# A transformer block in one pipeline: a written-out prologue for the first pair, and weight rounding moved into two attention steps

## The chip, the cores and the metric

The kernel runs on one core of a Trainium2 chip. The metric is the device time of the whole program in microseconds (us); lower is better. The time before is 1756.65 us, the median of three runs (1755.38 to 1760.77).

## The reference, cut to what matters

```python
mod = (silu(c) @ wmod).reshape(4, 6, 1, 256)        # c: 4 x 256; six rows for each batch
h = layernorm(x) * (1 + ca) + sa                    # x: 4 x 1024 x 256, float32
q, k, v = h @ Wq, h @ Wk, h @ Wv                    # 16 heads of 64
q, k, v = (t.reshape(16, 4, 1024, 64) for t in (q, k, v))  # straight from (4,1024,16,64): rows mix
out = softmax(causal(q @ k.T / 8)) @ v
x = x + ga * (out @ proj_w.T + proj_b)
h = layernorm(x) * (1 + cb) + sb
# fp4(): blocks of 16, scale = max|x|/6, values rounded to 0 .5 1 1.5 2 3 4 6
z = silu(fp4(h) @ fp4(w_gate).T) * (fp4(h) @ fp4(w_up).T)   # 704 wide
x = x + gb * (fp4(z) @ fp4(w_down).T)
```

## The kernel before

The reshape of q, k and v makes each 128 rows of a batch carry two complete attention problems (g = 0 and 1) of 1024 positions and 64 channels. So the work is 32 **pairs**, each of 128 rows, and nothing passes from one pair to another but the weights and the modulation rows. `Pair(half, c)` names one; `p + 1` is the next.

For a pair the stages are these. Layer norm on VectorE and GpSimd (`statistics1`, `normalize1`, `layer_norm1`). A transpose of h (`trans_h`, with `evac_hT` and `lo_hT`). Six projections of 512 columns (`project`, unit 0 to 5): two of q, two of k, two of v. Each product is taken as high and low part, so a projection is six matmuls (`three`, L1081). All units go through one PSUM bank, `pS`: ScalarE copies it to `tok` (`evac_tok`, L694), TensorE transposes `tok` back into `pS` (`trans_qk`, L1114), ScalarE writes the high part of q or k (`evac_qk`, L680), VectorE the low part (`lo_qk`, L883), and only then may the next unit be projected. The v units go to a scratch in memory and come back by positions (`v_store`, `v_load`).

Then, for each g, the row maxima of the scores: `max_scores` (L1137) fills `mx`, `maxima` (L893) reduces it, eight tiles of 128 to 1024 columns; the two engines take turns. `trans_max` and `evac_m` (L701) turn the eight columns of maxima to rows with a minus sign, and a DMA (`m_copy`) puts them where the score matmul adds them. Scores (`scores`), `exps`, a mask on GpSimd and `values` (L1182) follow in 20 units, then output projection, second layer norm, rounding to the grid on VectorE (`quantize`, ten instructions), the gated product and the down projection (`behind`).

All of this is software-pipelined. `step(p)` runs over 160 **ticks**. In it TensorE does attention of pair p, projections and the first maxima (g = 0) of pair p+1, `trans_h` of p+2, and `behind` of p-1 and the end of p-2. The order of each engine's instructions is written by hand in five tables, one per engine (`PE_AT`, `ACT_AT`, `DVE_AT`, `POOL_AT`, `SP_AT`): a number says in which tick an item is issued. A tick is only a place in the order of that engine, not a time; the engines meet through semaphores. On TensorE the matmuls of `values` are issued one by one between the other items of the tick.

The weights are brought in and split into high and low part by chunks (`CH`, `load_weights`, `split_hi` on ScalarE, `split_lo` on VectorE): six chunks of Wq, Wk, Wv, two of proj_w, three of gate and up (`GU`, 1024, 1024 and 768 wide), two of w_down (`WD`, 704 wide). GU and WD are rounded first (`quantize_weights`) and transposed (`trans_weights`). `Chain.link` makes VectorE wait for each instruction of a chain before the next. Before the first step the kernel computes the modulation rows: six small matmuls with `cT` (L1046), rows written to memory and read back for all partitions. The rest stands in steps too: `run` begins with a step -1 that has no attention and with a step 0, and both carry the preparation of weights.

## Time and profile before

| | us |
|---|---|
| median of the three timed runs | 1756.65 |
| the profiled execution, its own time | 1761.37 |
| its span, first to last instruction | 1759.6 |
| TensorE busy (matmul) | 1675.5 (95%) |
| VectorE busy | 1382.4 (79%) |
| ScalarE busy | 740.7 (42%) |
| GpSimd busy | 232.5 (13%) |

The times are of one profiled execution of the program. Busy time of TensorE counts matmuls whose ends are modelled, so 95% is not its peak. The granted clock is the share of TensorE's full speed that it was given; its mean over the span is 0.973.

### The profile page before, as it was taken

How to read it: one execution, taken by the hardware profiler on the slowest of the kernel's cores; microseconds unless marked ns; L12 is line 12 of the kernel's file. 1: busy time of each engine (PE TensorE's matmuls, PEld its weight loads, DVE VectorE, ACT ScalarE, POOL GpSimd, SP SyncE). 2: the span in 40 equal slices, each digit the busy share in tenths (PEclk: the TensorE clock that was granted, in tenths of full speed). 3: DMA queues.
4: the chain of work that ended last, by engine and by line, in shares of the span. 5: the costliest groups of instructions: out<-in, count | busy, mean ns of one | idle time of the engine just before them, and what ended most of it. 6: DMA issues, size and time to landing. Idle time of an engine off the chain costs nothing.

```text
span 1759.6 us, 31833 instructions
## 1 busy us (share of the span) xinstructions
PE 1675.5 (95%) x11390; PEld 1522.8 (87%) x11390; DVE 1382.4 (79%) x3383; ACT 740.7 (42%) x1430; POOL 232.5 (13%) x521
## 2 busy tenths in 40 slices
PE   4589999999999999999999999999999999999984
PEld 1378989999999999999999998999999899999974
DVE  4786878888887888887878887787888788878764
ACT  2244444444444444444444444444444444444420
POOL 1011111111111111111111111111111111111100
PEclk9599999999999999999999999999999999999995
DMA  6222233223222332232233223232322222233210
GB/s 144 66 75 70 70 76 82 70 63 79 68 72 76 81 79 61 67 75 70 70 76 93 71 58 79 58 76 70 88 73 65 80 70 70 70 76 82 56 47 10
DMA packets 188029, 126.80 MB, mean 72 GB/s; under 512 B 153048, under 2 KB 167384, under 8 KB 185824
## 3 DMA queue, kind: packets, MB, share of 16 engines
q1 hardware_dynamic: 187872, 124.78, 28.3%
q8 instruction: 90, 1.47, 0.4%
q14 instruction: 67, 0.55, 0.1%
HBM read 53.15 MB, written 37.77 MB: 52 GB/s over the span
## 4 chain that ended last, share of the span: by engine, by line
PE 89%; DVE 4%; DMA 3%; issue 2%; SPq 1%; ACT 1%; POOL 0%; POOLq 0%; DVEq 0%
PE po L1182 24%; PE mx L1137 9%; PE sT L1162 8%; PE sT L1160 8%; PE pF L1083 6%; PE pF L1085 5%; PE pF L1087 5%; PE pS L1083 5%; PE pS L1087 5%; PE pS L1085 5%; PE pS L1114 3%; DMA area<-v_scr 2%; PE pF L1202 2%; PE pF L1256 1%; DVE mx L893 1%
## 5 line engine op out<-in xcount | busy, mean ns | idle before, releaser
L1182 PEld LDWEIGHTS po<-area 128*128 128x128 f32 x4608 | 673.7, 191 | 38.0 <-DMA area<-v_scr 8.3
L1182 PE MATMUL po<-area 128*128 128x65 f32 x4608 | 665.2, 259 | 5.1 <-DMA area<-v_scr 4.9
L709 ACT ACTIVATE area<-sT 128x512 f32<-128x512 f32 (+1 forms) x640 | 351.6, 555 | 403.5 <-PE sT L1162 401.8
L893 DVE CUSTOM_DVE_ANT_0 mx<-mx,mask_b 128x128 f32<-128x128 f32 (+7 forms) x512 | 389.9, 767 | 117.3 <-PE mx L1137 108.2
L1160 PE MATMUL sT<-q_st,k_st 128*128 128x512 f32 (+3 forms) x768 | 290.4, 378 | 1.8 <-issue 1.1
L1137 PE MATMUL mx<-k_st,q_st 128*128 128x512 f32 (+3 forms) x768 | 266.3, 385 | 17.1 <-DVE m_col L893 13.7
L1162 PE MATMUL sT<-q_mx,k_one 65*128 65x512 f32 (+3 forms) x768 | 279.0, 376 | 0.0
L622 POOL TENSOR_SCALAR_AFFINE_SELECT area<-area 128x128 f32<-128x128 f32 (+1 forms) x384 | 147.3, 387 | 825.5 <-ACT area L709 825.4
L1083 PE MATMUL pS<-w_hi,h_hi 128*128 128x512 f32 x384 | 163.4, 426 | 13.8 <-DVE h_lo L875 5.4
L1137 PEld LDWEIGHTS mx<-k_st,q_st 128*128 128x128 f32 x768 | 138.5, 192 | 32.6 <-DVE m_col L893 17.4
L694 ACT COPY tok<-pS 128x512 f32<-128x512 f32 x192 | 112.2, 584 | 118.8 <-PE pS L1087 118.8
L1087 PE MATMUL pS<-w_hi,h_lo 128*128 128x512 f32 x384 | 157.3, 410 | 0.0
L1085 PE MATMUL pS<-w_lo,h_hi 128*128 128x512 f32 x384 | 156.9, 409 | 0.0
L1160 PEld LDWEIGHTS sT<-q_st,k_st 128*128 128x128 f32 x768 | 146.7, 191 | 10.7 <-issue 1.3
L1162 PEld LDWEIGHTS sT<-q_mx,k_one 65*128 65x128 f32 x768 | 146.8, 191 | 7.0
L883 DVE TENSOR_TENSOR q_st<-pS,q_st 64x512 fp32r<-64x512 f32 x128 | 88.4, 690 | 54.9 <-ACT q_st L680 52.9
L730 ACT ACTIVATE hq<-pF 128x384 f32<-128x384 f32 x64 | 29.7, 465 | 199.8 <-PE pF L1087 199.8
L1114 PE MATMUL pS<-ident,tok 128*128 128x128 f32 x512 | 100.1, 279 | 2.0 <-ACT tok L694 2.0
L883 DVE TENSOR_TENSOR k_one<-pS,k_st 64x512 fp32r<-64x512 f32 x128 | 88.1, 688 | 11.6 <-ACT k_st L680 7.5
L1083 PEld LDWEIGHTS pS<-w_hi,h_hi 128*128 128x128 f32 x384 | 74.5, 194 | 26.2 <-issue 9.8
L634 POOL TENSOR_TENSOR mv<-mv,mhalf 128x1 f32<-128x1 f32 x32 | 17.6, 549 | 551.2 <-DVE mv L928 551.2
L680 ACT CAST k_st<-pS 64x512 fp32r<-64x512 f32 x128 | 78.1, 610 | 26.3 <-PE pS L1114 24.7
(133 smaller groups left out, 2724.4 us busy)
## 6 DMA issues: line engine op xcount, KB each, us to landing
k_st<-k_st SPq DMA_DIRECT2D x32, 512.0 KB, 4.2
v_scr<-tok SPq DMA_DIRECT2D x64, 256.0 KB, 2.0
q_mx<-q_st SPq DMA_DIRECT2D x64, 256.0 KB, 3.3
area<-v_scr SPq DMA_DIRECT2D x64, 256.0 KB, 3.6
o_scr<-o_pos SPq DMA_DIRECT2D x128, 128.0 KB, 3.1
area<-o_scr SPq DMA_DIRECT2D x32, 512.0 KB, 3.3
...
```

The costliest lines, as they stand in the source:

```text
L622: g.affine_select(out=v, in_=v, compare_op=ALU.is_ge, fill=0.0, base=0, pattern=[[0, n], [1, P]], channel_multiplier=-1).then_inc(tri_ok, 1)
L709: a.activation(probs[:, k % SLOTS, 0:UCOLS[u]], sT[:, k % 2, 0:UCOLS[u]], ACT.Exp, scale=SCALE).then_inc(exp_ok, 1)
L883: v.tensor_tensor(head_rows(lo, u, b), head_cols(b), head_rows(hi, u, b).bitcast(F32), ALU.subtract).then_inc(qklo_ok, 1)
L893: v.tensor_tensor_reduce(src, src, mask_b[:, (NT - 1 - t) * P:], 1.0, -3e38, ALU.add, ALU.max, accum_out=m_col[:, g, t:t + 1]).then_inc(mx ...
L1083: mm(dst, stat[0], mov[0], start=first, stop=False)
L1085: mm(dst, stat[0], mov[1], start=False, stop=False)
L1087: return mm(dst, stat[1], mov[0], start=False, stop=final)
L1114: last = tr(pS[:, j * P:(j + 1) * P], tok[:, j * P:(j + 1) * P], ident[:, :])
L1137: last = mm(mx[:, c0 + a:c0 + b], q, k_st[:, p.par, HD * g + a:HD * g + b], start=True, stop=True)
L1160: mm(sT[:, k % 2, o:o + n], k_st[:, p.par, ks], q_st[:, p.par, qs], start=True, stop=False)
L1162: last = mm(sT[:, k % 2, o:o + n], k_one[:, p.par, ks], q_mx[:, g, q0:q0 + n], start=False, stop=True)
L1182: last = mm(po[:, t % 4, :], probs[:, k % SLOTS, o + P * i:o + P * (i + 1)], v_pos[:, p.par, g, kt, :], start=(u in (0, 3) and i == 0), st ...
```

## The change

`run` loses step -1. In its place every engine has a prologue written out for pair 0 (and the layer norm of pair 1), then step 0 follows. In the prologue:

- the first two modulation rows are computed twice: once with silu(c) of the first batch copied over 128 columns (`c_wide`), so that the result stands in all partitions of `sT` and VectorE applies it to pair 0 directly, and once as before, for the row that goes to memory for the pairs behind;
- the first four projections of pair 0 go into four banks (`unit_bank`: the halves of `mx` and of `sT`) and not into `pS`;
- the six chunks of Wq, Wk, Wv and the two of proj_w are prepared there; modulation rows 2 to 5 are computed in its middle;
- the memset of `k_one` goes from VectorE to GpSimd, and each weight chunk has a semaphore of its own.

The rounding and preparation of the five GU and WD chunks is in steps 0 and 1 (all but the last `split_lo`, tick 166, in step 0), in the order GU, WD, GU, WD, GU. The tables of all engines are new, with variants for pair 0 and pair 31 (`order`). The 640 columns of the fifth maximum are made as 320 and 320 and not as 512 and 128.

```diff
 PE_AT = {
-    "scores": [6, 11, 18, 29, 34, 47, 60, 63, 73, 75, 81, 84, 89, 90, 103, 120, 126, 130, 133, 151],
-    "values": [16, 20, 33, 41, 61, 67, 68, 86, 87, 88, 93, 94, 95, 104, 123, 125, 138, 148, 159, 162],
-    "max1": [3, 5, 17, 22, 31, 38, 51, 59], "trans_max1": [69], "max0": [96, 97, 98, 100, 106, 117, 127, 137],
-    "trans_max0": [158], "proj": [15, 30, 54, 78, 91, 109], "trans_qk": [19, 35, 62, 85], "trans_h": [139],
-    "trans_o": [39, 53], "proj_o": [52, 58], "trans_h2": [92], "gate": [99, 116], "up": [102, 131],
-    "trans_hq": [145, 174], "down": [164, 181], "prepare": [40, 56, 114, 143, 184, 240, 296],
+    "scores": [12, 13, 19, 24, 31, 45, 63, 68, 72, 73, 85, 86, 91, 92, 105, 109, 125, 129, 135, 155],
+    "values": [18, 22, 30, 38, 67, 69, 70, 88, 89, 90, 95, 96, 97, 107, 113, 124, 137, 154, 159, 169],
+    "max1": [3, 10, 20, 25, 29, 35, 46, 59], "trans_max1": [71],
+    "max0": [98, 99, 101, 104, 108, 111, 126, 138], "trans_max0": [156], "proj": [16, 28, 53, 84, 93, 106],
+    "trans_qk": [21, 32, 66, 87], "trans_h": [119], "trans_o": [36, 52], "proj_o": [49, 56], "trans_h2": [94],
+    "gate": [100, 110], "up": [102, 130], "trans_hq": [150, 174], "down": [171, 183],
+    "prepare": [61, 76, 103, 128, 153],
+}
...
 ACT_AT = {
-    "exp": [5, 10, 15, 20, 26, 34, 40, 44, 50, 55, 61, 63, 67, 73, 81, 91, 93, 103, 120, 140], "m1": [43],
-    "m0": [141], "tok": [13, 21, 37, 57, 80, 86], "qk": [17, 31, 41, 62], "h": [122], "oT": [24, 32],
-    "h2T": [74], "tanh": [76, 85], "hqT": [137, 167],
-    "prepare": [3, 4, 6, 18, 33, 60, 90, 162, 185, 219, 305],
+    "exp": [1, 3, 13, 21, 32, 37, 41, 45, 48, 55, 58, 69, 70, 85, 90, 92, 98, 105, 127, 153], "m1": [44],
+    "m0": [156], "tok": [12, 18, 40, 57, 80, 89], "qk": [15, 29, 43, 63], "h": [120], "oT": [23, 30],
+    "h2T": [73], "tanh": [88, 91], "hqT": [138, 165], "prepare": [36, 47, 75, 106, 128],
+}
...
 DVE_AT = {
-    "max1": [5, 7, 13, 23, 27, 31, 38, 48], "max0": [89, 90, 92, 98, 110, 117, 130, 140],
-    "normalize": [28, 78, 94, 163], "qk": [19, 34, 50, 67], "h": [152], "stats1": [79], "norm1": [87],
-    "oT": [33, 35], "residual": [40, 49], "norm2": [59], "quant_h2": [60, 63, 64, 73], "h2T": [81],
-    "hidden0": [104, 108, 111, 116, 128], "hidden1": [131, 139, 141, 149, 151], "hqT": [146, 177],
-    "result": [180],
-    "quant_w": [68, 86, 88, 91, 99, 106, 112, 114, 127, 145, 153, 162, 174, 186, 204, 226, 253, 262, 275, 281],
-    "prepare": [11, 12, 18, 32, 37, 65, 132, 170, 214, 234, 302],
+    "max1": [7, 8, 17, 23, 26, 30, 35, 48], "max0": [82, 92, 96, 100, 119, 122, 133, 142],
+    "normalize": [29, 72, 87, 160], "qk": [19, 32, 52, 66], "h": [156], "stats1": [73], "norm1": [83],
+    "oT": [31, 36], "residual": [42, 50], "norm2": [56], "quant_h2": [60, 62, 63, 67], "h2T": [80],
+    "hidden0": [99, 107, 108, 121, 131], "hidden1": [137, 140, 143, 146, 152], "hqT": [145, 162],
+    "result": [181],
+    "quant_w": [3, 4, 5, 16, 40, 46, 57, 58, 61, 74, 81, 91, 94, 113, 115, 118, 124, 127, 130, 139],
+    "prepare": [47, 64, 101, 135, 166],
+}
...
+    "prepare": [51, 60, 92],
...
+def order(p, first, steady, end):
+
+    return first if p.index() == 0 else end if p.index() == PAIRS - 1 else steady
...
+        def unit_bank(p, u):
+
+            first = [mx[:, 0:512], mx[:, 512:1024], sT[:, 0, :], sT[:, 1, :]]
+            return first[u] if p.index() == 0 and u < QK else pS[:, :]
...
         CH = ([("W", n, 1) for n in range(3 * EC)] + [("PW", n, 1) for n in range(EC)]
-              + [("GU", n, min(4, GUC - n)) for n in range(0, GUC, 4)] + [("WD", n, 1) for n in range(EC)])
-        FIRST = EC
+              + [("GU", 0, 4), ("WD", 0, 1), ("GU", 4, 4), ("WD", 1, 1), ("GU", 8, GUC - 8)])
...
-        PLACE = [0, 1, 2, 1, 0, 2] + [0, 1] + [0, 1, 2] + [3] * EC
+        PLACE = [0, 1, 2, 4, 0, 1] + [2, 1] + [2, 3, 2, 3, 2]
...
+        c_wide = xr[:, :].rearrange("p (k n) -> p k n", k=EC)
+        w_mod = [area[:, c0:c0 + 2 * E * EC].rearrange("p (k n) -> p k n", k=EC) for c0 in (2048, 3072, 2048)]
...
             load_x(Pair(0, 0))
-            for n in range(FIRST):
+            for n in range(4):
                 load_weights(n)
+            load_mod(1)
+
+            load_weights(4)
+            load_weights(5)
+
+            sp.wait_ge(prep_pe, 2)
+            load_mod(2)
+
+            load_weights(6)
+            load_x(Pair(0, 1))
 
             sp.wait_ge(prep_dve, MOD_A)
             sp.dma_start(row1_scr, mod_row1).then_inc(row1_out, 16)
-            sp.dma_start(w_mod[:, :, 2 * E:6 * E], wmod[:, 2 * E:6 * E].rearrange("(k p) n -> p k n", p=P)).then_inc(in_mod[1], 16)
             load_rows1(Pair(0, 0))
-            for n in range(FIRST, 3 * EC):
-                load_weights(n)
+            dup_k(Pair(0, 0))
+            load_weights(7)
             sp.dma_start(pb_row[:, :], proj_b.partition_broadcast(P)).then_inc(in_pb, 16)
+            for g in range(2):
+                if SP_AT["dup_q"][g] < TICKS:
+                    dup_q(Pair(0, 0), g)
+            v_store(Pair(0, 0), 0)
+            load_weights(FIRST)
+            v_store(Pair(0, 0), 1)
+            load_weights(FIRST + 1)
+
             sp.wait_ge(prep_dve, MOD_STEPS)
             sp.dma_start(row2_scr, mod_row2).then_inc(row2_out, 16)
+
+            sp.wait_ge(ones_ok, 2)
+            v_load(Pair(0, 0))
+            m_copy(Pair(0, 0), 0)
             run(step, sp)
...
+            g.memset(k_one[D:D + 1, :, :].bitcast(F32), 1.0).then_inc(ones_ok, 1)
+            pool.wait_ge(ones_ok, 1)
...
+            split_hi(0)
+            split_hi(1)
             evac_hT(Pair(0, 0))
+            split_hi(2)
+            evac_tok(Pair(0, 0), 0)
+            split_hi(3)
+            evac_tok(Pair(0, 0), 1)
+            evac_qk(Pair(0, 0), 0)
+            evac_tok(Pair(0, 0), 2)
+            evac_qk(Pair(0, 0), 1)
+            evac_tok(Pair(0, 0), 3)
+            evac_qk(Pair(0, 0), 2)
+            split_hi(4)
+            evac_qk(Pair(0, 0), 3)
+            split_hi(5)
+            evac_tok(Pair(0, 0), 4)
+            split_hi(6)
+            evac_tok(Pair(0, 0), 5)
+            split_hi(7)
+            evac_hT(Pair(0, 1))
+            evac_m(Pair(0, 0), 0)
...
+            ch.link(v.tensor_copy(c_wide, cT[:, 2, :, 0:1].to_broadcast([P, EC, P])))
...
+                if p.index() == 0:
+
+                    dve.wait_ge(ln1, 4)
+                    dve.wait_ge(prep_pe, 1)
+                    v.scalar_tensor_tensor(s, sT[:, 0, E:2 * E], 1.0, s, ALU.add, ALU.mult).then_inc(mod1, 1)
+                    dve.wait_ge(mod1, 1)
+                    v.tensor_tensor(s, s, sT[:, 0, 0:E], ALU.add).then_inc(mod1, 1)
...
+            p0, p1 = Pair(0, 0), Pair(0, 1)
+            statistics1(p0)
+            normalize1(p0)
             split_lo(0)
-            normalize1(Pair(0, 0))
+            lo_hT(p0)
             split_lo(1)
+            split_lo(2)
+            split_lo(3)
+            lo_qk(p0, 0)
+            modulation_rows1(prep_chain)
+            lo_qk(p0, 1)
+            lo_qk(p0, 2)
+            lo_qk(p0, 3)
+            split_lo(4)
+            split_lo(5)
+            statistics1(p1)
             modulation_rows2(prep_chain)
-            lo_hT(Pair(0, 0))
+            normalize1(p1)
+            maxima(p0, 0, 0)
+            maxima(p0, 0, 1)
+            split_lo(6)
+            maxima(p0, 0, 2)
+            maxima(p0, 0, 3)
+            maxima(p0, 0, 4)
+            split_lo(7)
+            maxima(p0, 0, 5)
+            lo_hT(p1)
+            maxima(p0, 0, 6)
+            maxima(p0, 0, 7)
...
+
+            pe.wait_ge(prep_dve, 3)
+            modulation(0, sT[:, 0, :], wide=True)
+            modulation(0, pF[0][0:B, :])
...
-                for a in range(0, n, 512):
-                    b = min(a + 512, n)
+                c0, w = (512 * (t % 2), n) if t < 4 else (192, 320) if t == 4 else (0, 512)
+                for a in range(0, n, w):
+                    b = min(a + w, n)
...
+            p0, p1 = Pair(0, 0), Pair(0, 1)
+            now(trans_h(p0))
+            now(project(p0, 0))
+            now(project(p0, 1))
+            now(trans_qk(p0, 0))
+            now(project(p0, 2))
+            now(trans_qk(p0, 1))
+            now(project(p0, 3))
+            now(trans_qk(p0, 2))
+            modulation(1, pF[1][0:B, :])
+            now(trans_qk(p0, 3))
+            pe.wait_ge(prep_dve, MOD_A)
+            modulation(2, pF[0][0:B, :])
+            now(project(p0, 4))
+            now(max_scores(p0, 0, 0))
+            now(max_scores(p0, 0, 1))
+            now(project(p0, 5))
+            pe.wait_ge(prep_dve, MOD_STEPS)
+            trans_weights(6)
+            now(max_scores(p0, 0, 2))
+            now(max_scores(p0, 0, 3))
+            now(trans_h(p1))
+            now(max_scores(p0, 0, 4))
+            trans_weights(7)
+            now(max_scores(p0, 0, 5))
+            now(max_scores(p0, 0, 6))
+            now(max_scores(p0, 0, 7))
+            now(trans_max(p0, 0))
...
-    step(Pair(0, -1), att=False, last=False, tail=False, prep=0)
-    step(Pair(0, 0), last=False, tail=False, prep=1)
-    step(Pair(0, 1), tail=False)
+    step(Pair(0, 0), last=False, tail=False, prep=0)
+    step(Pair(0, 1), tail=False, prep=1)
...
```

## Rows read from the trace of the kernel before

**Rows 1.** Windows: stretch, length, busy PE, PEld, DVE, ACT, POOL (counts), PEclk, DMA, GB/s.

```profile
0.00:30.00 30.00, 9.87 (x14) 1.46 (x14) 11.51 (x19) 6.98 (x8) 4.83 (x12) 1.00 0.68 153
30.00:58.00 28.00, 17.41 (x56) 12.33 (x56) 14.15 (x22) 10.12 (x17) 0.00 (x0) 0.66 0.31 86
58.00:87.35 29.35, 15.31 (x43) 10.79 (x43) 27.71 (x48) 2.71 (x5) 2.72 (x3) 0.56 0.27 75
87.35:138.01 50.66, 45.66 (x277) 39.58 (x277) 41.15 (x83) 22.32 (x44) 6.33 (x14) 0.91 0.26 67
...
188.31:1663.92 1475.61, 1472.44 (x10267) 1355.60 (x10266) 1195.64 (x2983) 657.29 (x1276) 205.69 (x461) 1.00 0.29 72
```

**Rows 2.** Timeline of ScalarE, the negation of row maxima: start, duration, instruction, releaser.

```profile
87.35 0.27 ACT L701 ACTIVATE m_rows<-mx 8x128 fp32r<-8x128 f32 x1 [1.55 <-PE mx L1144]
...
138.01 0.27 ACT L701 ACTIVATE m_rows<-mx 8x128 fp32r<-8x128 f32 x1
...
1663.92 0.27 ACT L701 ACTIVATE m_rows<-mx 8x128 fp32r<-8x128 f32 x1
```

**Rows 3.** View of waits, TensorE, 188 to 1664 us: total us, times, longest.

```profile
PE po L1182 <- DMA area<-v_scr: 3.0, 5, 0.9
```

**Rows 4.** Timeline, TensorE, the first 45 us (columns as in rows 2).

```profile
7.00 3.58 PE L1046 MATMUL sT<-area,cT 128*4 128x512 f32 x4 [7.00 <-DVE cT L814]
...
20.22 0.45 PE L1076 MATMUL pS<-ident,xs 128*128 128x128 f32 x1 [9.64 <-POOL xs L613]
...
31.92 0.77 PE L1083 MATMUL pS<-w_hi,h_hi 128*128 128x512 f32 x1 [5.41 <-DVE h_lo L875]
...
38.27 0.50 PE L1083 MATMUL pS<-w_hi,h_hi 128*128 128x512 f32 x1 [2.12 <-DVE q_st L883]
...
41.50 1.12 PE L1114 MATMUL pS<-ident,tok 128*128 128x128 f32 x4 [0.68 <-ACT tok L694]
```

**Rows 5.** Timeline, ScalarE and VectorE, the first 45 us.

```profile
1.71 3.47 DVE L808 MEMSET k_one<- 1x4096 f32 x1 [1.71 <-PEq L1373]
...
26.55 0.68 DVE L825 COPY area<-sT 4x512 f32<-4x512 f32 x1 [10.68 <-PE mx L1046]
...
30.90 0.41 DVE L835 SCALAR_TENSOR_TENSOR area<-xr,area 4x256 f32<-4x256 f32 x1
...
31.69 1.22 DVE L853 TENSOR_TENSOR w_lo<-rows,w_hi 128x1024 fp32r<-128x1024 f32 x1
...
34.86 0.58 ACT L694 COPY tok<-pS 128x512 f32<-128x512 f32 x1 [9.09 <-PE pS L1087]
...
42.66 1.24 ACT L680 CAST q_st<-pS 64x512 fp32r<-64x512 f32 x2 [1.21 <-PE pS L1114]
```

**Rows 6.** Timeline, VectorE, first and last of the second weight chunk, next maximum after it.

```profile
70.65 1.22 DVE L792 TENSOR_REDUCE amax<-area 128x64 f32<-128x1024 f32 x1
...
80.19 0.97 DVE L893 CUSTOM_DVE_ANT_0 mx<-mx,mask_b 128x768 f32<-128x768 f32 x1
```

**Rows 7.** Grouped lines of VectorE, 58 to 140 us: count, busy us, mean ns, idle before.

```profile
L853 DVE TENSOR_TENSOR gu_lo<-pF,gu_hi 128x512 fp32r<-128x512 f32 (+1 forms) x6 | 3.6, 641 | 0.0
...
L792 DVE TENSOR_REDUCE amax<-hq 128x44 f32<-128x704 f32 x2 | 1.8, 885 | 0.4 <-DMA hq<-in_L_ffn_w_down_dram 0.4
...
L792 DVE TENSOR_REDUCE amax<-rows 128x48 f32<-128x768 f32 x1 | 0.9, 948 | 0.0
```

**Rows 8.** Costliest groups of the page, whole span (columns as in rows 7).

```profile
L893 DVE CUSTOM_DVE_ANT_0 mx<-mx,mask_b 128x128 f32<-128x128 f32 (+7 forms) x512 | 389.9, 767 | 117.3 <-PE mx L1137 108.2
...
L1137 PE MATMUL mx<-k_st,q_st 128*128 128x512 f32 (+3 forms) x768 | 266.3, 385 | 17.1 <-DVE m_col L893 13.7
...
L883 DVE TENSOR_TENSOR q_st<-pS,q_st 64x512 fp32r<-64x512 f32 x128 | 88.4, 690 | 54.9 <-ACT q_st L680 52.9
```

**Rows 9.** Timeline around one steady step boundary, ScalarE and TensorE.

```profile
447.50 0.48 ACT L737 CAST t_hi<-pF 128x384 fp32r<-128x384 f32 x1 [0.29 <-PE pF L1256]
...
448.69 0.33 PE L1137 MATMUL mx<-k_st,q_st 128*128 128x384 f32 x1
```

296 lines of the change are left out of this document (171 added, 125 removed), and 3 rows, old and new, of the table DVE_END.

## The prediction

> **What bounds the kernel now.** I read the page first, then the windows view cut at the points where ScalarE negates a row of maxima [rows 2]. That instruction marks the end of a pair's first maxima, once for each pair, so its distances are the lengths of the steps. Pair 0 has it at 87.35 us, pair 1 at 138.01, pair 31 at 1663.92. The last 30 steps take 1525.91 us, 50.86 each. In the stretch from 188.31 to 1663.92 TensorE is busy 1472.44 of 1475.61 us at full clock, VectorE 1195.64 (81%) [rows 1]: the steady part is TensorE's. The view of waits has one row for its matmuls there, 3.0 us for v coming back from memory [rows 3]. From 1663.92 to the end are 95.7 us, a chain of the last pairs in which each engine waits for the other.
>
> The start is different. Up to 138.01 VectorE is busy 11.51 + 14.15 + 27.71 + 41.15 = 94.5 us and idle 43.5. In the first 58 us it is idle for 32.3. From 58 to 87.35 it is busy 27.71 of 29.35, with TensorE at 15.31 and a clock of 0.56. In step 0 it has 41.15 of 50.66, TensorE 45.66 at 0.91 [rows 1]. So the start is first latency, then VectorE, then a mixture, and it is in the first 138 us that the change can win.
>
> **Part 1, the prologue up to pair 0's negated maxima (87.35 before).** I follow the chain.
>
> - To h. The first modulation takes 3.58 us from 7.00 on [rows 4]. Two of them are now in a row (the wide one streams the same 512 columns), 7.0 to 14.2. Beside the second, VectorE applies the rows from PSUM, so the way through memory that held the transpose until 20.22 [rows 4] is gone. The transposes start at about 14.2, 6 us earlier. The memset of `k_one` takes VectorE 3.47 us [rows 5]; on GpSimd no row shows it. Between 1 us and twice that, from 3 us on, it ends at 4 to 10 us, and GpSimd is wanted at about 8 us; I take no cost, and 2 us at worst.
> - To the first projection. After the transposes come ScalarE's copy and VectorE's low part, one `split_lo` of 1.22 us for 1024 columns [rows 5] and, scaled from it to 256, some 0.4 us for each of the first two: about 17 us, where before it was 31.92 [rows 4], because the modulation rows 2 to 5 stood in front.
> - Four units of q and k. Six matmuls take 2.6 us at half clock (0.43 each by the starts from 31.92 on) and 1.4 at full. Before, each unit also waited for copy 0.58, transposes 1.12, two casts 1.24 and two subtractions of 0.69, as the 2.12 us before 38.27 show [rows 4, 5, 8], 6.35 us from unit to unit. Now the next unit runs beside these. ScalarE has per unit 0.58 + 1.24 and a `split_hi`, taken at the 1.22 of a `split_lo`, that is 3.0 us, so a unit takes 3 to 4.5 us. The fourth ends at 25 to 29 us.
> - The other modulations take 2 x 3.58 with one set of transposes between: 33 to 38 us. Units 4 and 5 wait for the last two low parts of Wv and end at about 42.
> - VectorE then makes the rows, eleven instructions from 26.55 to 31.31 before [rows 5], 4.8 us; now 38 to 43. The transposes of proj_w wait for them, then ScalarE and VectorE: 47 us.
> - Six maxima remain (up to 1 us each on VectorE, 767 ns in the mean, with a matmul pair and a handover between) and the second proj_w chunk: 11 us. The negation comes at 58 us; 55 if the clock stays full throughout, 62 if it is half.
>
> Gain of part 1: 87.35 - 58 = 29 us.
>
> **Part 2, step 0 (50.66 before).** It now carries the rounding. The second chunk took VectorE from 70.65 to 80.19, less one maximum of about 0.75: 8.8 us for ten instructions at 1024 columns [rows 6]. By the widths of its reduce (1.22, 0.948, 0.885 us) [rows 6, 7], the 768-wide chunk takes 6.9 and each of the two 704-wide ones 6.4: in all 2 x 8.8 + 6.9 + 2 x 6.4 = 37.3 us. Four `split_lo` of the five: 4 x 0.64 + 4 x 0.55 = 4.8. The work of the step itself: 16 maxima x 0.767 = 12.3, eight subtractions x 0.69 = 5.5 [rows 8], and about 3 for normalising and layer norm. Together 63 us of VectorE for some 40 of TensorE at full clock. VectorE bounds the step. The 8.8 us hold the gaps of the chain; for those between all other instructions I add 2.5. Two waits come on top: adjacent maxima, for which VectorE must wait until TensorE has refilled `mx`, 3 us; and the fourth q/k unit, whose transposes in TensorE's order stand behind the transposes of the second rounded chunk (ticks 76 and 87), so that VectorE has 2.3 us of work for a chain of 5: 3 us. Step 0: 71.5 us, 67 at best, 77 at worst. Loss of part 2: 21 us.
>
> Pair 1's negation then comes at 58 + 71.5 = 129.5 us. The sum can be checked from the other side: VectorE's 94.5 us of work by then, less 3.5 for the memset, plus 1.3 for the copy and the two row operations, are 92.3, so 37 idle would remain of 43.5.
>
> The DMAs moved with it are covered: each GU or WD load is issued after the `split_lo` that frees its place and has over 3 us before its rounding; only the SP queue waits there.
>
> **Part 3, the steady steps.** The order of TensorE's items is almost the old one, with the same work. From the negation to the first values of the next step the same nine items stand in both tables, so the wait for v, 3.0 us in all [rows 3], stays. The 640-column maximum has the same columns and as many matmuls; a mean matmul there is 385 ns [rows 8], and I take 0 between a gain and a loss of 0.1 us for a step. Reordering elsewhere: also 0, with 0.2 us a step (6 us in all) as the bound either way. Step 1 keeps 50.3. **The end**, 95.7 us, is the same chain: 0, bounds 2 us.
>
> **Sum.** -29 + 21 + 0 = -8.5 us before rounding. On the profiled execution: span 1759.6 to 1751.1, its own time 1761.37 to 1752.9. The median of the runs shown lies 4.7 us under the profiled execution, so I forecast 1748 us.
>
> **The rivals.**
>
> *The clock takes the gain.* From 58 to 87.35 TensorE had pauses behind VectorE and a granted clock of 0.56, that is mostly 1.2 GHz [rows 1]. Step 0 is now such a stretch. Its TensorE time was 45.66 at 0.91; at 0.56 it is 45.66 x 0.91 / 0.56 = 74 us, more than VectorE's 66. Then both alternate as the bound, step 0 takes 78, pair 1 comes at 136 to 138 and the time is 1755 to 1757. For it: the 0.56. Against: TensorE would be busy 60% or more and not 52%. The Trainium skill, page "TensorE: Matmul & The Clock Gate", section "HAM oscillation — how this bites in real kernels", has the same mechanism as a rule: work in bursts shorter than the waits between them starts each burst at the low clock. By it this rival would hold; the trace agrees for 58 to 87 us with its 0.56.
>
> *A steady wait, the other side.* VectorE's new order has the low part of the second hidden transposes (`hqT` 1) before the first two maxima, and ScalarE's has two exponentials before its cast. TensorE's third maximum needs the first one reduced. Before, the cast ended at 447.98 and TensorE began the third maximum at 448.69 [rows 9]. In the new order the cast waits for a second exponential: 448.3, then the subtraction (0.69 for 512 columns [rows 8], so some 0.55 for these 384) and a maximum of 128 columns, under half the mean of 0.767, make 449.2; the two small score matmuls now ahead of it, with a value matmul beside each, some 0.6 us, bring TensorE there at 449.3. The margin is 0.1 us. If each step comes 0.5 us late, 30 steps cost 15 us and the time is 1763. It decides from 0.3 us a step on. Against it: VectorE is idle 19% of the time, and other orders may cover it.
>
> *Steady steps gain.* By my bound 0.2 us each, 6 us, or a prologue of 55: 1739 to 1742. The change is said to be about the first pair, but it replaces every table, so this can be.
>
> **How the numbers follow.** A measurement tells about 0.3% from no change, 5.3 us: faster is under 1751.4, slower over 1761.9. Forecast 0.58, its own range 1742 to 1752; the clock 0.20; the steady wait 0.11; the larger gain 0.11. Faster: nearly all of the first and the whole last, 0.67. Same: 0.22, the clock's case with the rims of the others. Slower: 0.11. For 8 in 10 the range reaches from 1739 into the clock's case: 1758.
>
> **What would show it.** ScalarE's first negation near 58 us (part 1), the second near 130 (part 2), with VectorE over 90% busy between them; the clock of that stretch, over 0.7 for the forecast and under 0.6 for the first rival; then 50.8 us a step, or 51.2 and more with waits of the third maximum for VectorE in TensorE's waits; 95 us from pair 31's negation to the end. It is wrong if step 0 needs over 77 us or the prologue over 64.

## The result, and the profile of the changed kernel

The changed kernel takes 1748.58 us, the median of four runs (1746.95 to 1752.85). The kernel before, on the same chip, takes 1756.38 (1755.38 to 1760.77). The ratio is 0.9947, with a 95% interval from 0.9931 to 0.9964: faster by about half a per cent. The profiled execution took 1752.85 us with a span of 1751.1, before it was 1761.37 and 1759.6.

The sum came out as forecast. Its terms did not all do so, and this is what the rest is about. In both kernels the profiled execution is the slowest one on record; the other three of the changed kernel had spans of 1745.2 to 1747.2. First the windows of the changed kernel, cut at ScalarE's negations of pairs 0, 1, 2 and 31. The columns are those of [rows 1].

```profile
0.00:30.00 30.00, 19.77 (x58) 9.51 (x58) 16.16 (x25) 14.52 (x21) 5.93 (x11) 0.94 0.84 193
30.00:51.33 21.33, 12.29 (x43) 8.01 (x43) 17.21 (x40) 3.70 (x8) 2.02 (x3) 0.71 0.58 159
51.33:125.82 74.49, 58.55 (x292) 50.60 (x293) 61.10 (x109) 23.91 (x48) 7.70 (x15) 0.75 0.17 46
125.82:179.04 53.22, 52.39 (x336) 48.18 (x335) 37.34 (x94) 21.87 (x43) 6.87 (x16) 0.92 0.30 75
179.04:1654.62 1475.58, 1473.98 (x10267) 1358.41 (x10265) 1197.51 (x2984) 640.70 (x1276) 200.09 (x461) 1.00 0.29 72
1654.62:1751.10 96.48, 64.93 (x406) 58.17 (x404) 54.72 (x137) 18.09 (x37) 5.63 (x15) 0.83 0.13 33
```

The negations themselves, from ScalarE's timeline; they answer to [rows 2]:

```profile
51.33 0.27 ACT L790 ACTIVATE m_rows<-mx 8x128 fp32r<-8x128 f32 x1 [6.82 <-PE mx L1288]
...
125.82 0.27 ACT L790 ACTIVATE m_rows<-mx 8x128 fp32r<-8x128 f32 x1
...
179.04 0.27 ACT L790 ACTIVATE m_rows<-mx 8x128 fp32r<-8x128 f32 x1
...
1654.62 0.27 ACT L790 ACTIVATE m_rows<-mx 8x128 fp32r<-8x128 f32 x1
```

| part | before, us | after, us | difference | forecast |
|---|---|---|---|---|
| to pair 0's negation | 87.35 | 51.33 | -36.0 | -29 |
| step 0 | 50.66 | 74.49 | +23.8 | +21 |
| step 1 | 50.30 | 53.22 | +2.9 | 0 |
| 29 steady steps | 1475.61 | 1475.58 | 0.0 | 0 |
| from pair 31's negation to the end | 95.7 | 96.5 | +0.8 | 0 |
| span | 1759.6 | 1751.1 | -8.5 | -8.5 |

The prologue gained 7 us more than forecast, and steps 0 and 1 lost nearly as much again. Up to pair 1's negation VectorE is busy 94.5 us in both kernels; what the change took away is its idle time there, 31.4 us for 43.5. These 12.2 us are the gain, and 3.7 of them are lost again behind, in step 1 and at the end. Where the prologue's time went is in TensorE's timeline of its first 41 us (start, duration, instruction, and in brackets the idle time before it with its releaser), against [rows 4]:

```profile
6.68 3.78 PE L1187 MATMUL sT<-area,xr 128*128 128x512 f32 x4 [6.68 <-DVE xr L922]
10.39 2.58 PE L1187 MATMUL pF<-area,cT 128*4 128x512 f32 x4
12.90 0.33 PE L1217 MATMUL pS<-ident,xs 128*128 128x128 f32 x1
...
15.39 0.80 PE L1224 MATMUL mx<-w_hi,h_hi 128*128 128x512 f32 x1 [2.05 <-DVE w_lo L962]
...
25.07 1.88 PE L1187 MATMUL pF<-area,cT 128*4 128x512 f32 x4
26.88 0.66 PE L1258 MATMUL sT<-ident,tok 128*128 128x128 f32 x4
27.47 1.88 PE L1187 MATMUL pF<-area,cT 128*4 128x512 f32 x4
32.28 0.80 PE L1224 MATMUL pS<-w_hi,h_hi 128*128 128x512 f32 x1 [2.93 <-DVE w_lo L962]
...
37.89 1.09 PE L1207 MATMUL pF<-ident,rows 128*128 128x128 f32 x8 [0.35 <-DVE area L944]
```

The modulation (four records on 512 columns) takes 3.78 us in its wide form as the first work of TensorE. In its narrow form (`128*4`) it takes 2.58 us right behind, and 1.88 us at 25.07, after ten microseconds of projections. The kernel before ran the narrow form three times, at 3.58 us each in [rows 4] and in the first row here, and then at 2.33:

```profile
20.81 3.58 PE L1046 MATMUL sT<-area,cT 128*4 128x512 f32 x4
24.18 2.33 PE L1046 MATMUL mx<-area,cT 128*4 128x512 f32 x4
```

By 29.4 everything but the two v units is done; then the fifth unit waits 2.93 us for the low part of the last Wv chunks.

What VectorE waited for in step 0 is in the view of waits from 51.3 to 125.8 us (engine, its line, releaser: us in total, times, longest):

```profile
DVE k_one L998 <- ACT k_st L769: 4.4, 1, 4.4
...
DVE mx L1009 <- PE mx L1281: 2.4, 3, 1.2
...
DVE wd_lo L962 <- ACT wd_hi L748: 1.5, 2, 1.2
...
DVE q_st L998 <- ACT q_st L769: 1.3, 1, 1.3
...
DVE rden L1014 <- PE po L1326: 0.4, 1, 0.4
```

VectorE is busy 61.10 of 74.49 us there, so idle 13.4. These five rows make 10.0, and the other 3.4 are shorter gaps between instructions. The largest row, 4.4 us, is one wait of the low part of the fourth q and k unit. Two rows of the timeline (TensorE, then VectorE) show where that comes from:

```profile
81.19 1.54 PE L1207 MATMUL pF<-ident,hq 128*128 128x128 f32 x6 [2.14 <-DVE hq L915]
...
88.19 1.41 DVE L998 TENSOR_TENSOR k_one<-pS,k_st 64x512 fp32r<-64x512 f32 x2 [4.35 <-ACT k_st L769]
```

TensorE waits 2.14 us for VectorE to finish rounding the second chunk, transposes it, projects the fourth unit and transposes that. Meanwhile VectorE, whose next instruction needs that unit, has nothing to do.

The steady part, 190 to 1640 us, has one row in TensorE's waits that answers to [rows 3], and none of the maxima for VectorE:

```profile
PE po L1326 <- DMA area<-v_scr: 1.6, 3, 0.6
```

### The profile page after: what moved, and what is told of

It reads as the page before. It is cut to its first block, busy times and chain, and to the rows that moved or that the text cites. A ratio compares the mean times of both kernels' runs of the same rounds, so it can differ in the third digit from the quotient of the medians.

```text
span 1751.1 us, 31868 instructions
## 1 busy us (share of the span) xinstructions
PE 1681.9 (96%) x11394; PEld 1532.9 (88%) x11394; DVE 1384.1 (79%) x3385; ACT 722.8 (41%) x1430; POOL 228.2 (13%) x520
## 4 chain that ended last, share of the span: by engine, by line
PE 91%; DVE 5%; issue 2%; DMA 1%; ACT 1%; SPq 0%; POOL 0%; POOLq 0%; DVEq 0%; ACTq 0%
PE po L1326 24%; PE sT L1306 9%; PE mx L1281 9%; PE sT L1304 9%; PE pF L1224 7%; PE pF L1226 6%; PE pF L1228 5%; PE pS L1224 5%; PE pS L1228 5%; PE pS L1226 5%; PE pS L1258 3%; PE pF L1346 2%; PE pF L1400 1%; DMA area<-v_scr 1%; PE mx L1288 1%
## 5 line engine op out<-in xcount | busy, mean ns | idle before, releaser
L1326 PEld LDWEIGHTS po<-area 128*128 128x128 f32 x4608 | 682.0, 193 | 29.2 <-DMA area<-v_scr 5.4
L1306 PE MATMUL sT<-q_mx,k_one 65*128 65x512 f32 (+3 forms) x768 | 287.6, 387 | 0.0
L1281 PE MATMUL mx<-k_st,q_st 128*128 128x512 f32 (+4 forms) x768 | 268.2, 388 | 11.3 <-DVE m_col L1009 10.9
L712 POOL TENSOR_SCALAR_AFFINE_SELECT area<-area 128x128 f32<-128x128 f32 (+1 forms) x384 | 140.8, 370 | 796.1 <-ACT area L798 795.4
L1224 PE MATMUL pS<-w_hi,h_hi 128*128 128x512 f32 x376 | 156.9, 417 | 5.9 <-DVE w_lo L962 2.9
L1304 PEld LDWEIGHTS sT<-q_st,k_st 128*128 128x128 f32 x768 | 148.5, 193 | 13.4 <-issue 1.3
L1228 PE MATMUL pS<-w_hi,h_lo 128*128 128x512 f32 x376 | 150.5, 400 | 0.0
L1226 PE MATMUL pS<-w_lo,h_hi 128*128 128x512 f32 x376 | 150.4, 400 | 0.0
L1224 PE MATMUL pF<-gu_hi,t_hi 128*128 128x384 f32 (+1 forms) x256 | 89.1, 348 | 1.0 <-DVE t_lo L1064 1.0
L1228 PEld LDWEIGHTS pS<-w_hi,h_lo 128*128 128x128 f32 x376 | 72.0, 192 | 17.3
L769 ACT CAST q_st<-pS 64x512 fp32r<-64x512 f32 x124 | 75.2, 606 | 26.7 <-PE pS L1258 25.2
```

Of the source, the lines that this page charges most:

```text
L712: g.affine_select(out=v, in_=v, compare_op=ALU.is_ge, fill=0.0, base=0, pattern=[[0, n], [1, P]], channel_multiplier=-1).then_inc(tri_ok, 1)
L1224: mm(dst, stat[0], mov[0], start=first, stop=False)
L1226: mm(dst, stat[0], mov[1], start=False, stop=False)
L1228: return mm(dst, stat[1], mov[0], start=False, stop=final)
L1281: last = mm(mx[:, c0 + a:c0 + b], q, k_st[:, p.par, HD * g + a:HD * g + b], start=True, stop=True)
L1304: mm(sT[:, k % 2, o:o + n], k_st[:, p.par, ks], q_st[:, p.par, qs], start=True, stop=False)
```

## The experiments

The experiments are numbered in the order in which they ran. All times of ScalarE's negations stand in one table, in us. A kernel with several runs has its median; the ratio is to the kernel before, run on the same chip.

| experiment | pair 0 | pair 1 | pair 2 | steps 0 + 1 | span | time, ratio |
|---|---|---|---|---|---|---|
| changed kernel | 51.33 | 125.82 | 179.04 | 127.7 | 1751.1 | 1748.58, 0.9947 (0.9931 to 0.9964) |
| E11, the same again | 51.29 | 124.63 | 174.75 | 123.5 | 1747.5 | 1748.34, 0.9944 (0.9925 to 0.9963) |
| E1, old steady order | 51.35 | 125.57 | 179.00 | 127.7 | 1751.2 | 1752.96, one run |
| E2, transposes later | 48.97 | 118.44 | 171.17 | 122.2 | 1741.9 | 1743.62, one run |
| E3, maximum first | 50.76 | 120.59 | 173.64 | 122.9 | 1744.9 | 1746.65, one run |
| E4, 16 columns rounded | 48.94 | 104.47 | 154.58 | 105.6 | 1724.4 | 1726.16, one run |
| E5, both orders | 50.80 | 117.25 | 170.27 | 119.5 | 1740.5 | 1742.74, 0.9912 (0.9888 to 0.9935) |
| E6, last chunk in step 1 | 50.78 | 117.11 | 173.99 | 123.2 | 1744.9 | 1746.45, 0.993 (0.9904 to 0.9956) |
| E10, fourth low part later | 48.88 | 114.64 | 169.95 | 121.1 | 1744.7 | 1743.22, 0.9909 (0.9893 to 0.9926) |
| E9, TensorE kept busy | 50.78 | 120.87 | 170.96 | 120.2 | 1745.1 | 1746.87, one run |
| E12, both orders and busy | 51.38 | 115.58 | 167.32 | 115.9 | 1744.5 | 1744.43, 0.9903 (0.9886 to 0.992) |
| E7, one bank | 59.93 | 134.12 | 187.56 | 127.6 | 1759.7 | 1761.42, one run |
| E8, rows through memory | 56.83 | 129.54 | 182.34 | 125.5 | 1752.9 | 1754.65, one run |

### Is the kernel the same in each execution?

The changed kernel was run again, unaltered (E11).

> The changed kernel itself, unaltered, for a second profile and times beside the run before this one. Expected: step 0 at 74 to 75 us and step 1 at 53, as measured; pair 0's negation anywhere from 48.9 to 51.4 us, since the runs with the same prologue showed 48.97 to 51.35; ratio to the kernel before 0.993 to 0.996.

Windows of steps 0 and 1 in that execution, and of the first 9.4 us of its step 1:

```profile
51.29:124.63 73.34, 56.57 (x293) 48.81 (x293) 61.10 (x109) 23.75 (x47) 7.65 (x14) 0.78 0.18 47
124.63:174.75 50.12, 48.70 (x336) 44.47 (x334) 37.37 (x94) 21.82 (x44) 6.88 (x16) 1.00 0.32 80
...
124.63:134.00 9.37, 7.95 (x55) 6.90 (x53) 4.28 (x13) 3.58 (x8) 1.28 (x4) 1.00 0.62 156
```

Both steps came out shorter than was expected of them. Step 1 takes 50.12 us at a granted clock of 1.00; in the first execution it took 53.22 at 0.92, with the same 336 matmuls. So the +2.9 of step 1 does not come with the order of work in every execution. It goes with the clock at the border of the steps: in the first execution the 10 us from 124 on had a clock of 0.52, as this window shows, and here the first 9.4 us of step 1 have 1.00.

```profile
124.00:134.00 10.00, 10.00 (x43) 9.23 (x42) 2.89 (x11) 2.56 (x6) 0.99 (x3) 0.52 0.35 75
```

The Trainium skill, page "TensorE: Matmul & The Clock Gate", section "What's actually happening", says of the matmuls at the start of a kernel that their number at the low clock differs from run to run. These two executions show the like in the middle of one: 3.1 us apart in step 1 alone.

The prologue differs between executions too. The eleven executions in the table that have it unaltered are those but E7 and E8; their first negation comes at 48.88 to 51.38 us. In E2 (48.97) the first 30 us have a granted clock of 1.00, in the changed kernel (51.33) 0.94. For all that follows it means that one profile shows the prologue to about 2.5 us and steps 0 and 1 to about 4.

### The steady order

Here (E1) pairs 2 to 30 use the five tables of the kernel before; only SyncE's third `o_store` stands at tick 167 and not 164.

```diff
+    if 1 < p.index() < PAIRS - 1:
+        return {id(PE_AT): PE_OLD, id(ACT_AT): ACT_OLD, id(DVE_AT): DVE_OLD, id(POOL_AT): POOL_OLD, id(SP_AT): SP_OLD}[id(steady)]
```

> The changed kernel with the steady tables of the kernel before for the steps of pairs 2 to 30 (one tick of SP's o_store moved by three), everything else as changed. My theory: the new steady order is worth nothing, steps of 50.7 to 50.8 us and a span within 3 us of the changed kernel's 1751.1. Rival: the new order has a wait in each step (it measured 50.78 against 50.69 before), then the old one gives back 2 to 3 us, span 1748 to 1749. Second rival: the new order saves the waits for v, then the span is 2 us longer.

Windows of the 29 steady steps, of the first of them and of a later one:

```profile
179.00:1652.72 1473.72, 1471.54 (x10267) 1356.40 (x10266) 1195.67 (x2984) 657.72 (x1276) 206.62 (x461) 1.00 0.29 73
179.00:232.80 53.80, 52.85 (x357) 48.26 (x355) 41.49 (x104) 22.76 (x45) 7.10 (x16) 0.97 0.27 67
...
334.13:384.71 50.58, 50.58 (x357) 46.72 (x355) 41.25 (x104) 22.67 (x45) 7.24 (x16) 1.00 0.29 72
```

With the old order the steady steps take 1473.72 us and the end 98.5; with the new one 1475.58 and 96.5. The span differs by 0.1 us. By these sums the new steady tables bring nothing and do no harm. The single steps, from negation to negation, say more. The median of the 29 is 50.64 us in E1 and 50.72 in the kernel before; in all twelve executions with the new tables it is 50.79 to 50.84. So the new order costs 0.07 us a step against the kernel before and 0.15 against E1, that is 2 to 4 us in 29 steps. E1's sum hides this, as its first steady step, where the new order changes to the old one, takes 53.80 us. Which instructions of the new order cost the time is not shown.

The rest of the difference between executions lies in a few steps each. Two steps of the changed kernel, and the one row that TensorE's view of waits has for the second:

```profile
331.56:382.35 50.79, 50.79 (x357) 46.87 (x355) 41.41 (x104) 22.07 (x44) 6.92 (x16) 1.00 0.29 71
534.69:586.35 51.66, 51.03 (x357) 46.85 (x355) 41.41 (x104) 22.14 (x44) 6.92 (x16) 1.00 0.31 80
...
PE po L1326 <- DMA area<-v_scr: 0.6, 1, 0.6
```

The second is 0.9 us longer, and in it TensorE waits 0.6 us for v from memory. The kernel before has six steps that are over 0.3 us longer than its median, the changed kernel three and E5 one. Together they are 4.4, 2.4 and 0.5 us longer. Most have a wait for a DMA, of v or of a row of maxima. So the 0.0 of the steady part in the table is no equality of the two orders: the usual step got 0.07 us slower and fewer steps met a late DMA.

### What the prologue's parts are worth

The first experiment (E7) gives every unit the bank `pS` again, and lets projections and transposes take turns.

```diff
-            first = [mx[:, 0:512], mx[:, 512:1024], sT[:, 0, :], sT[:, 1, :]]
-            return first[u] if p.index() == 0 and u < QK else pS[:, :]
+            return pS[:, :]
```

> The changed kernel, with pair 0's four q/k units in the one bank pS as before: each unit waits for the two subtractions of the one before, and the order on TensorE and ScalarE is project, transpose, project. Nothing else differs. My theory: a unit takes 5 to 6 us instead of 2.5 to 3.5 (it was 6.35 in the kernel before), so pair 0's negation comes 7 to 10 us after the 49 to 51 us of the changed kernel, and the later steps don't change. Rival: the loads of the weights and the modulation in the middle hide it, then it is under 4 us.

TensorE's timeline of three first matmuls of a unit:

```profile
14.69 0.50 PE L1223 MATMUL pS<-w_hi,h_hi 128*128 128x512 f32 x1 [2.05 <-DVE w_lo L961]
...
20.68 0.80 PE L1223 MATMUL pS<-w_hi,h_hi 128*128 128x512 f32 x1 [2.99 <-DVE q_st L997]
...
27.22 0.59 PE L1223 MATMUL pS<-w_hi,h_hi 128*128 128x512 f32 x1 [2.28 <-DVE q_st L997]
```

From unit to unit it is 6.0 and 6.5 us, near the 6.35 that [rows 4] showed before, with waits of 2.3 to 3.0 us for VectorE's subtraction. The negation comes at 59.93 and not at 51.33: the four banks are worth 8.6 us, and up to 11 against the executions in which the prologue took 48.9. That is as much as the whole change gained; without them it would be worth nothing (1761.42 against 1757.0 for the kernel before, one run).

The second (E8) leaves out the wide modulation. Pair 0 gets its rows as before, through memory and on GpSimd, and on the DMA queue only the first two weight chunks stand ahead of these rows.

```diff
-            for n in range(4):
+            for n in range(2):
                 load_weights(n)
...
             sp.wait_ge(prep_dve, MOD_A)
             sp.dma_start(row1_scr, mod_row1).then_inc(row1_out, 16)
             load_rows1(Pair(0, 0))
+            for n in range(2, 4):
+                load_weights(n)
...
-            modulation(0, sT[:, 0, :], wide=True)
```

> The changed kernel without the wide modulation: the rows for pair 0 go through memory and GpSimd as before, and everything behind them waits. The other loads stand in the same order. My theory: the transposes of h start at 17 to 19 us instead of 12.9, and pair 0's negation comes 4 to 6 us later than 49 to 51 us. Rival: the low parts of the first weight chunks are then done before h is, so the first projection loses only 2 to 3 us.

TensorE's timeline, the first transpose of h:

```profile
18.47 0.45 PE L1209 MATMUL pS<-ident,xs 128*128 128x128 f32 x1 [8.22 <-POOL xs L703]
```

The transpose starts at 18.47 and not at 12.90, 5.6 us later, and the negation comes 5.5 us later (56.83 for 51.33). The later loads are not seen in it: the first projection waits for its low parts 2.05 us in both kernels. The prediction had said 6. If the two effects add up, which no run shows, four banks and broadcast rows together are 14 of the prologue's 36 us; the other 22 (modulation rows behind the first units, weights of the first pair ahead of all others, proj_w prepared in the gaps) were not taken apart.

### What the rounding in step 0 costs

Here (E4) `quantize_weights` rounds only the first 16 columns of each chunk, so that the chain of ten instructions stays and its length goes.

```diff
-                w = m * E if kind == "GU" else FF
+                w = BLK
```

> The rounding of the weights works on 16 columns of each chunk instead of 704 to 1024; the instructions and waits stay, the other weights are left unrounded. My theory: VectorE bounds step 0, so with some 29 us less of VectorE work it falls from 74.5 to 52 to 55 us and the span to 1729 to 1732. Rival: the low clock of TensorE and the hand-overs bound it, then step 0 keeps 60 us or more, span over 1736.

Windows of steps 0 and 1:

```profile
48.94:104.47 55.53, 48.84 (x293) 42.29 (x293) 33.56 (x106) 23.50 (x47) 5.62 (x14) 0.89 0.23 62
104.47:154.58 50.11, 48.73 (x336) 44.49 (x334) 37.35 (x94) 21.83 (x44) 6.88 (x16) 1.00 0.32 80
```

VectorE has 27.5 us less to do in step 0 (33.56 for 61.10), and the step is 18 to 19 us shorter (55.53 for 73.34 and 74.49; 52 to 55 was expected). It is not the full 27.5, for at 55.5 us TensorE, 48.84 busy, is nearer to its own bound. So the rounding on VectorE is what makes step 0 long, as predicted. A part of the 18 to 19 us comes by way of the clock: it rises to 0.89, and TensorE's busy time for the same 293 matmuls falls from 56.6 and 58.6 to 48.8.

### The waits in step 0, and two better orders

The first edit (E2) moves the second chunk's transposes on TensorE behind those of the fourth q and k unit, with ScalarE's and VectorE's shares of it.

```diff
-    "prepare": [61, 76, 103, 128, 153],      # TensorE
+    "prepare": [61, 88, 103, 128, 153],
-    "prepare": [36, 47, 75, 106, 128],       # ScalarE
+    "prepare": [36, 64, 75, 106, 128],
-    "prepare": [47, 64, 101, 135, 166],      # VectorE
+    "prepare": [47, 67, 101, 135, 166],
-    "prepare": [51, 60, 92],                 # SyncE
+    "prepare": [51, 66, 92],
```

> In step 0 the transposes of the second rounded weight chunk (and what follows them on ScalarE, VectorE and SP) stand behind the fourth q/k unit and no longer in front of it. My theory: VectorE's wait of 4.35 us for that unit comes from this order alone; it goes, step 0 takes 70 to 71.5 us instead of 74.5, span 1747 to 1748.5. Rival: VectorE only waits elsewhere, or the low clock of TensorE sets the step, and step 0 stays within 1 us of 74.5.

VectorE's timeline, the same instruction as above, and the windows of the two steps:

```profile
80.89 1.41 DVE L998 TENSOR_TENSOR k_one<-pS,k_st 64x512 fp32r<-64x512 f32 x2 [0.55 <-ACT k_st L769]
```

```profile
48.97:118.44 69.47, 54.09 (x292) 46.46 (x293) 60.78 (x109) 23.78 (x47) 8.53 (x15) 0.79 0.19 50
118.44:171.17 52.73, 51.92 (x336) 47.74 (x335) 37.34 (x94) 21.78 (x43) 6.85 (x16) 0.93 0.30 76
```

The wait falls from 4.35 to 0.55 us, and step 0 from 73.3 or 74.5 to 69.5, with the same work on VectorE. This wait was a mechanism that the prediction had named (3 us), and it is shown to be real: 3.8 us and what hangs on it. In E11, with the order unaltered, it is 4.4 us again.

The second edit (E3) lets pair 1's last maxima pass ahead of the last two instructions of the last chunk's rounding.

```diff
-    "quant_w": [..., 118, 124, 127, 130, 139],
+    "quant_w": [..., 118, 124, 127, 157, 158],
-    "prepare": [..., 153],       # TensorE
+    "prepare": [..., 173],
-    "prepare": [..., 128],       # ScalarE
+    "prepare": [..., 164],
-    "prepare": [..., 166],       # VectorE
+    "prepare": [..., 169],
```

> In step 0 the last two parts of the rounding of the last chunk stand behind the last maximum of pair 1 and the layer norm low part on VectorE, and the transposes of that chunk go into step 1. My theory: at the step's end VectorE is the bound and then idle for 5.3 us, so pair 1's negation comes 3.5 to 4 us earlier and most of it stays: span 1747.5 to 1749. Rival: step 1 gives it back, because TensorE is the bound there and the moved transposes and a low clock come on top: span 1750 to 1752.

Step 0 takes 69.83 us and step 1 53.05, together 122.9 against 123.5 and 127.7. The first step gains what was moved out of it; whether the sum gained can't be told by one run.

Both edits together (E5):

> The two moves of the runs before in one kernel: the transposes of the second rounded chunk behind the fourth q/k unit (it took step 0 from 74.49 to 69.47 us), and the last parts of the rounding behind pair 1's last maximum (to 69.83). My theory: they take away different waits, so they add: step 0 at 65 to 67 us, step 1 at 52 to 53, span 1737 to 1742, and a clear gain over the changed kernel's 1748.6 median. Rival: both shorten the same thing, TensorE's stretch at the low clock, so the second is worth under 1.5 us: step 0 at 68 to 69.5, span 1741 to 1744.

```profile
50.80:117.25 66.45, 54.07 (x287) 46.36 (x287) 57.11 (x105) 22.96 (x45) 9.00 (x15) 0.80 0.20 52
117.25:170.27 53.02, 50.87 (x342) 46.34 (x340) 41.28 (x99) 22.55 (x45) 7.14 (x16) 0.97 0.29 76
```

These windows of steps 0 and 1 make 119.5 us. The median is 1742.74 and the ratio 0.9912: 6 us under the changed kernel and 14 under the one before. Its interval and that of the changed kernel still touch, at 0.9931 to 0.9935, so the further gain is likely and not yet shown.

Two further edits on top of these try to take still more out of step 0. The one (E6) moves the last chunk's rounding on past pair 1's maxima (the last four items of `quant_w` at 143, 157, 158, 161, and VectorE's last `prepare` at 176):

> As the run before, and the whole rounding of the last chunk (768 columns, about 6.9 us of VectorE) behind pair 1's last maximum, its last part after the first normalisation of step 1. My theory: VectorE bounds step 0 and has 16 us idle in step 1, so another 3 to 4 us go: step 0 at 62 to 64, step 1 at 52 to 54, span 1734 to 1739. Rival: step 1, in which TensorE is the bound, has to wait for the output transposes behind it and gives all back: sum of both steps within 1 us of the run before.

TensorE's timeline, behind pair 1's negation at 117.11:

```profile
124.68 1.54 PE L1207 MATMUL pF<-ident,rows 128*128 128x128 f32 x6 [4.45 <-DVE rows L915]
```

The negation comes no earlier than with both orders (117.11 and 117.25), though VectorE has 2.6 us less to do ahead of it: it now waits 6.3 us for TensorE's score matmuls (3.9 with both orders). So with both orders in place VectorE alone no longer bounds step 0. And TensorE stands still for 4.45 us in step 1, with all its queue behind the transposes of a chunk that is not rounded yet. Step 1 takes 56.9 us. The other (E10) moves a `split_lo` past the maxima (VectorE's `prepare` 135 to 143):

> Both orders of e5 and the low part of the fourth rounded chunk behind pair 1's last maximum, where VectorE had waited 2.2 us for it. My theory: the wait goes and the maximum comes 2 to 3 us earlier: step 0 at 63.5 to 65 us, step 1 at 53, span 1737 to 1740 where e5 had 1740.5. Rival: as with the whole last chunk, step 1 gives it back: the two steps together stay within 1 us of e5's 119.5.

Step 0 gets 0.7 us shorter, step 1 2.3 us longer. Both times what left step 0 was paid for in step 1.

### The clock

Step 0 has a granted clock of 0.75 to 0.78. To see what this costs, 18 matmuls of 512 columns were added (E9) into a bank that is free at the time, six each ahead of two chunks' transposes and of pair 1's sixth maximum, where TensorE otherwise stands still.

```diff
+            def warm(n, count):
+                pe.wait_ge(prep_lo, split_count(n))
+                for _ in range(count):
+                    mm(pF[0][:, :], w_hi[:, 0, 0, 0:P], w_hi[:, 0, 0, 0:512], start=True, stop=True)
```

> The changed kernel with 18 extra matmuls of 512 columns on TensorE in step 0, six each where it waited longest for VectorE (before the transposes of the second and the fifth rounded chunk, before the sixth maximum); their results are overwritten and used by nobody. My theory: part of what steps 0 and 1 lose is the low clock that follows these waits; the clock from 51 us to pair 2's negation rises from 0.75 to over 0.85 and steps 0 and 1 together take 124 to 126 us and not 127.7. Rival: VectorE and the order bound step 0 and the extra matmuls only cost, 128 to 131 us together.

```profile
50.78:120.87 70.09, 55.92 (x311) 47.42 (x311) 60.75 (x109) 23.70 (x48) 7.95 (x14) 0.86 0.18 49
120.87:170.96 50.09, 48.66 (x336) 44.45 (x334) 37.19 (x94) 21.80 (x44) 7.02 (x16) 1.00 0.32 80
```

These are again the windows of the two steps. With more work on TensorE the clock rises to 0.86 and 1.00, and TensorE's busy time in step 0 falls from 56.6 and 58.6 to 55.9 us though it has 18 matmuls more. The two steps take 120.2 us, 3.3 and 7.5 less than in the two executions of the changed kernel, and less than the 124 to 126 expected. Step 1 takes 50.1 us, but so it did in E11 without the added matmuls; what only this run shows is step 0, 3.3 to 4.4 us shorter. Part of it is the wait for the fourth unit, which falls to 2.2 us. So the first rival was real, but smaller than its forecast: it wanted step 0 at 78 us with a clock of 0.56. The Trainium skill, page "TensorE: Matmul & The Clock Gate", section "HAM oscillation — how this bites in real kernels", has it that bursts of matmuls shorter than the waits between them start at the low clock each time. The prediction took this rule for step 0, but its condition does not hold there: TensorE was busy 58.55 of 74.49 us, and its longest wait was 2.6 us (the last row here). In the changed kernel's trace two windows within the step show a mixture of both levels, 0.74 and 0.62, and the step took 74.5 us:

```profile
90.00:112.00 22.00, 14.42 (x65) 11.51 (x65) 20.03 (x40) 4.05 (x8) 3.30 (x5) 0.74 0.34 90
112.00:124.00 12.00, 10.34 (x47) 9.54 (x47) 10.43 (x17) 2.87 (x7) 1.19 (x2) 0.62 0.01 1
...
PE mx L1281 <- DVE m_col L1009: 5.6, 4, 2.6
```

At last these matmuls and both orders together (E12):

> Both orders of the fifth experiment, and the 18 added 512-column matmuls of the ninth (six ahead of each of the transposes of the chunks of 704 and 768 columns, six ahead of pair 1's sixth maximum). Theory (low clock and waits are separate losses): with both orders the two steps 0 and 1 took 66.45 + 53.02 = 119.5 us, with the matmuls alone 70.09 + 50.09 = 120.2, in the changed kernel 127.7. Step 1 at the full clock is 50.1, so the matmuls take at least 2.9 us off, and together 115 to 117 us: a median of 1738 to 1740 against 1742.7 with both orders alone. Rival (the gains overlap, since both take the same wait of VectorE for the fourth q and k unit, or since the matmuls now stand in VectorE's way): 119 to 121 us and a median of 1742 to 1745.

Windows of step 0, step 1, the steady steps and the end:

```profile
51.38:115.58 64.20, 52.97 (x299) 45.16 (x299) 57.16 (x105) 22.95 (x46) 8.39 (x15) 0.85 0.21 54
115.58:167.32 51.74, 50.48 (x348) 46.20 (x346) 41.09 (x99) 22.58 (x45) 7.25 (x16) 1.00 0.31 77
167.32:1644.34 1477.02, 1474.27 (x10267) 1358.59 (x10265) 1197.00 (x2984) 640.71 (x1275) 200.38 (x461) 1.00 0.29 72
1644.34:1744.50 100.16, 69.08 (x406) 61.85 (x404) 54.72 (x137) 18.10 (x37) 5.63 (x15) 0.79 0.12 32
```

The two steps take 115.9 us, the shortest of all and as the theory had it. The time is not the theory's: 1744.43 and not 1738 to 1740. In the profiled execution the two steps' gain of 3.5 us on both orders alone is lost behind: the steady steps take 1477.0 us where they took 1474.1, and the end 100.2 where it took 96.1. None of the added matmuls stands there. The steady part's loss is in three steps of 52.12, 51.96 and 51.89 us, in each of which TensorE waits 0.8 to 1.0 us for a DMA; the median step is 50.80, as with both orders. By ratio the kernel (0.9903) and that with both orders (0.9912) can't be told apart, so the theory holds for the two steps and isn't shown for the whole.

## Why the forecast was right, and which terms of it were not

**What bounds the kernel.** Right. 29 steps are 1475.58 us after and 1475.61 before, and everything gained is ahead of them.

**Part 1, sized too small: -36.0 for -29.** The order of events was the predicted one, each of them earlier. The transposes of h began at 12.90 (14.2 forecast), the first projection at 15.39 (17), the modulations with all transposes were done at 29.4 (33 to 38), the v units at 37.5 (42), the transposes of proj_w began at 37.89 (43), the negation came at 51.33 (58). The term that failed is "the other modulations take 2 x 3.58": they took 1.88 each, 3.4 us of the 6.7 missed. The 3.58 in [rows 4] was the price of TensorE's first work of all, and it was carried over as if it were a constant of the instruction. The sign of it stood in the same trace: the third modulation took 2.33 us, and for the projections 0.43 us from start to start and 1.4 us for six were known as the half and the full clock. The modulation was not asked the same question, perhaps because the windows row gives PEclk as 1.00 up to 30 us [rows 1]. The units, too, were placed in the middle of 3 to 4.5 us and ran nearly back to back: four from 15.39 to 24.7, 2.3 each. For that time the prediction had taken ScalarE's work on a unit; with four banks TensorE's projections did not wait for it. What then stood in front was the wait of 2.93 us for the last Wv low parts, which the prediction named without a price of its own.

**The memset on GpSimd.** Right: 3.50 us from 2.76 on, and nobody waited for it.

**Part 2, sized too small: 74.5 for 71.5.** That VectorE's rounding makes the step long is shown by the rounding of 16 columns. Its work with the short gaps was put 1.0 us too high (63 + 2.5, measured 61.1 + 3.4), its waits 4.0 too low (6, measured 10.0). Of these, the fourth unit's wait was 4.4 for 3 and the adjacent maxima 2.4 for 3. Not in the sum at all were 3.2 us of waits for ScalarE and TensorE: 1.5 for `wd_hi`, 1.3 for `q_st`, 0.4 for `po`. The sign "VectorE over 90% busy" did not show, it was 82%; by the prediction's own sum, 63 of 71.5, it would have been 88%. The check from the other side missed as well: 94.5 us of work up to pair 1's negation and not 92.3, 31.4 idle and not 37.

**"Step 1 keeps 50.3".** In the recorded execution it did not: 53.22. In the second it did: 50.12. The forecast had treated the clock as something that a step has for itself, but in the recorded execution the first 8 us of step 1 ran at little more than half of it, as the window from 124 on shows.

**Part 3 and the end.** Right within the bounds: 0.0 and +0.8. But the 0.0 was not the forecast's "0" of the order. The usual steady step got 0.07 us slower (50.79 for 50.72), 2 us in all, and fewer steps with a late DMA gave it back. The prediction let the wait for v stay at 3.0 us; it was 1.6 here, 2.3 in E11 and none in E5.

**The sum.** Part 1 gained 6.7 us more than forecast (58 against 51.33), and behind it 3.0, 2.9 and 0.8 more were lost, which cancels to nothing. The mechanisms were in the main the right ones; that 1748.0 was met by 1748.6 is luck and not their doing. The second execution has a span of 1747.5, and there the same sum misses by 3.6 us.

**The rivals.** The clock: part of it came true, 0.75 and not 0.56; the added matmuls took 3.3 to 7.5 us off the two steps in one run. The steady wait: TensorE has no such row in 1450 us, and the 0.07 us a step are under the 0.3 from which it was to count. A larger gain by the prologue: it did come at 51, under the 55 of that case, but the two steps took it back.

**Left open.** Why one to four steady steps of an execution with the new tables are longer than the rest, most of them with a late DMA, and why these are not always the same steps. The 29 steps take 1473.8 to 1477.7 us by it, which matters as much as the last edits here. What in the new order makes the usual step slower. And how far the clock of step 0 could be raised by an order alone, without added matmuls.
